# A gated attention and feed-forward block: result banks, rounding order, bias, gates and warm-up changed together

**Profiler page.** One profiled execution on the slowest core, in us unless ns is written; L12 is line 12 of the kernel. 1 busy time (PEld: TensorE's weight loads), 2 busy tenths in 40 slices (PEclk: granted clock), 3 DMA queues, 4 the chain that ended last, 5 costly groups with the idle time before them and its releaser, 6 DMA issues.

```text
span 130.7 us, 1995 instructions; the slowest of 8 cores (127.7 to 130.7 us)
## 1 busy us (share of the span) xinstructions
PE 119.7 (92%) x745; PEld 77.0 (59%) x745; DVE 109.1 (84%) x188; ACT 81.7 (62%) x112; POOL 19.3 (15%) x42
## 2 busy tenths in 40 slices
PE   3936999999999999999999997799999999999970
PEld 3924887657888777557677665444444444455530
DVE  2151952897999989999999999999999999999972
ACT  4053048889895999899999999499999300000000
POOL 2050370021300005599200000000000000000000
PEclk9995589999999999999999999999999999999998
DMA  2499899999999997000000000000000000800016
GB/s 38 89 402 259 279 256 350 326 287 369 359 332 321 350 363 205 8 0 5 0 0 0 5 0 0 0 0 5 0 0 0 0 3 1 320 5 0 0 68 253
DMA packets 5481, 17.17 MB, mean 131 GB/s; under 512 B 992, under 2 KB 1248, under 8 KB 4576
## 3 DMA queue, kind: packets, MB, share of 16 engines
q1 hardware_dynamic: 5184, 17.05, 39.9%
q10 hardware_dynamic: 288, 0.00, 0.1%
HBM read 14.95 MB, written 2.10 MB: 130 GB/s over the span
## 4 chain that ended last, share of the span: by engine, by line
PE 58%; DVE 24%; ACT 6%; DMA 5%; issue 3%; POOL 1%; DVEq 1%; SPq 0%; ACTq 0%
PE ps_h L353 13%; PE ps_o L364 11%; PE ps_o L410 8%; DVE hq L882 8%; PE ps_h L382 8%; PE ps_t L340 7%; DMA x<-x_dram 5%; DVE x L900 4%; PE ps_t L342 3%; PE ps_t L341 3%; DVE hq L889 3%; PE ps_t L326 3%; ACT habs L546 2%; ACT hid L530 2%; DVE hmax L842 2%
## 5 line engine op out<-in xcount | busy, mean ns | idle before, releaser
L410 PE MATMUL ps_o<-projT,hq 128*128 128x512 bf16 (+1 forms) x128 | 27.5, 366 | 0.0
L382 PE MATMUL ps_h<-xqT,fcT 128*128 128x512 bf16 x96 | 23.2, 379 | 0.7 <-ACT xqT L503 0.7
L410 PEld LDWEIGHTS ps_o<-projT,hq 128*128 128x128 bf16 x128 | 12.5, 98 | 13.0
L882 DVE TENSOR_TENSOR hq<-hid,hinv 128x1024 int16<-128x1024 f32 (+2 forms) x14 | 19.2, 1370 | 0.1
L353 PE MATMUL ps_h<-norm,ctx 128*128 128x256 f32 x64 | 17.1, 428 | 0.7 <-ACT norm L503 0.7
L546 ACT ACTIVATE habs<-hid 128x1024 bf16<-128x1024 bf16 x16 | 16.9, 1076 | 0.4
L530 ACT ACTIVATE hid<-ps_h,fc_bias 128x512 f32<-128x512 f32 x24 | 15.9, 694 | 1.4 <-PE ps_h L382 1.3
L353 PEld LDWEIGHTS ps_h<-norm,ctx 128*128 128x128 f32 x64 | 13.7, 218 | 3.7 <-ACT norm L503 1.1
L364 PE MATMUL ps_o<-ctx,act 128*128 128x512 f32 x32 | 15.2, 602 | 0.0
L340 PE MATMUL ps_t<-eye,fc_raw 128*128 128x128 f32 x64 | 15.1, 278 | 0.0
L382 PEld LDWEIGHTS ps_h<-xqT,fcT 128*128 128x128 bf16 x96 | 8.9, 98 | 10.2 <-ACT xqT L503 0.8
(11 more groups left out here) (88 smaller groups left out, 198.0 us busy)
## 6 DMA issues: line engine op xcount, KB each, us to landing
fc_raw<-w_fc_dram SPq DMA_DIRECT2D x3, 1024.0 KB, 27.8
x<-x_dram SPq DMA_DIRECT2D x8, 256.0 KB, 8.4
ctx<-cols_dram SPq DMA_DIRECT2D x4, 512.0 KB, 16.9
ctx<-rows_dram SPq DMA_DIRECT2D x4, 512.0 KB, 20.5
proj_front<-w_proj_dram SPq DMA_DIRECT2D x2, 1024.0 KB, 23.2
proj_tail<-w_proj_dram SPq DMA_DIRECT2D x2, 1024.0 KB, 27.4
out_dram<-x SPq DMA_DIRECT2D x7, 256.0 KB, 2.0
fc_raw<-w_fc_dram SPq DMA_DIRECT2D x2, 512.0 KB, 15.2
```

Source lines behind the costliest of these rows:

```text
L382: mm = pe.matmul(hidden_bank(g, t), fcT[:, k, t * P:(t + 1) * P], xqT[:, k, TOK * g:TOK * (g + 1)], start=(k == 0), stop=(k == KT - 1))
L410: mm = pe.matmul(result_bank(GT * g + m, at), hq[g][:, t, m * P:(m + 1) * P], projT[:, t, at], start=False, stop=(last and t == tiles[-1]))
L882: nc.vector.tensor_tensor(hq[g][:, at, :].bitcast(I16), hid[g][:, at, :], hinv[:].unsqueeze(1).broadcast_to([P, at.stop - at.start, TOK]), ...
```

**Old kernel.**

| what | value |
|---|---|
| time, median of 3 runs | 132.8 us (132.49 to 132.93) |
| time of the profiled execution | 132.87 us |
| its span, slowest core (5) | 130.7 us |
| spans of the 8 cores | 127.7 to 130.7 us |
| TensorE matmul busy | 119.7 us (92%) |
| VectorE busy | 109.1 us (84%) |
| ScalarE busy | 81.7 us (62%) |
| GpSimd busy | 19.3 us (15%) |
| read from and written to HBM | 14.95 and 2.10 MB |

**Reference program.**

```python
x = x + tanh(g_xattn[0]) * xattn(layernorm(x), ctx, ctx)   # h = x @ ctx.T, g = gelu(h, tanh form), g @ ctx
x = x + tanh(g_ffn[0]) * ffn(layernorm(x), w_fc, b_fc, w_proj, b_proj)

def lowprec_linear(x, w, b, m_bits, bk):
    xq = block_quant(x, m_bits, bk)     # blocks of 32 along K share the exponent of their largest magnitude
    wq = block_quant(w, m_bits, bk)     # and are rounded to 3 mantissa bits
    return jnp.einsum('bsk,nk->bsn', xq, wq) + b

def ffn(x, w_fc, b_fc, w_proj, b_proj):
    h = gelu(lowprec_linear(x, w_fc, b_fc, 3, 32))        # exact gelu
    return lowprec_linear(h, w_proj, b_proj, 3, 32)
# x, ctx (32, 256, 512); w_fc (2048, 512); w_proj (512, 2048); all float32
```

**Modification.**

- The results of the second group are accumulated in the two `ps_h` and two `ps_t` banks, which `fc` has left by then, and no longer in `ps_o`.
- The second group's hidden values are rounded in halves of its tokens: tiles 4 and 5 for all hidden tiles, then 6 and 7. `project` and `finish` follow in the same halves. The last result tile is no longer cut in two.
- The bias is not added by matmul: GpSimd multiplies it with the gate and two accumulating DMAs add it to `x` in SBUF.
- The gates are loaded to one partition and spread to all by a matmul with ones; before, a DMA spread them.
- The warm-up is 20 matmuls, the gate matmul, 36 matmuls, and 8 behind each of the first two transpositions (as many as 72 instead of 48).
- The loads, and the steps of all engines, stand in another order: the first weight tiles are loaded and transposed earlier, between the steps of the attention.

```diff
--- before.py
+++ after.py
@@ -36,7 +36,7 @@
 LN1_OF = {m: n for n, tiles in enumerate(LN1) for m in tiles}
 RING = 2
 FC_RING = 4
-WARM = 48
+WARM = (20, 36, 8)
 
 PROJ_CUTS = HT.bit_length() - 1
 FC_CUTS = BLK.bit_length() - 1
@@ -46,14 +46,17 @@
 STEP_TO_INVERSE = 254 << 7
 
 
-TURNS = ([("xn", n) for n in range(0, 8)] + [("fc", 0), ("xq", 0), ("fc", 1)] + [("xq", n) for n in range(1, 4)]
-         + [("fc", n) for n in range(2, 16)] + [("xq", n) for n in range(4, 8)])
+TURNS = ([("xn", n) for n in range(0, 3)]
+         + [("fc", 0), ("xn", 3), ("fc", 1), ("fc", 2), ("xn", 4), ("xn", 5), ("fc", 3), ("xn", 6), ("fc", 4), ("xn", 7)]
+         + [("xq", n) for n in range(0, 4)] + [("fc", n) for n in range(5, 16)] + [("xq", n) for n in range(4, 8)])
 TURN = {step: n for n, step in enumerate(TURNS)}
 
-ROUNDS = [[(0, 4), (4, 8), (8, 12), (12, 16)],
-          [(0, 1), (1, 2), (2, 3), (3, 4), (4, 6), (6, 8), (8, 10), (10, 12), (12, 14), (14, 16)]]
-
-BIAS_ROWS = (0, 64, 96)
+
+ROUNDS = [[(0, 4, 0, 4), (4, 8, 0, 4), (8, 12, 0, 4), (12, 16, 0, 4)],
...
@@ -179,14 +183,12 @@
             n = t % (2 if g == 0 else FC_RING)
             return ps_h[:, n, :] if n < 2 else ps_t[:, n - 2].rearrange("p k n -> p (k n)")
 
-        def result_parts(m):
-
-            return [slice(0, D)] if m < MT - 1 else [slice(0, D // 2), slice(D // 2, D)]
-
-        def result_bank(m, at):
-
-
-            return ps_h[:, 0, at] if m == MT - 1 and at.stop == D else ps_o[:, m % GT, at]
+        def result_bank(m):
+
+            if m < GT:
+                return ps_o[:, m, :]
+            n = m - GT
+            return ps_h[:, n, :] if n < 2 else ps_t[:, n - 2].rearrange("p k n -> p (k n)")
 
         def per_block(scales, tiles):
 
@@ -219,36 +221,35 @@
 
             load_x(0)
             load_x(1)
+            load_x(2)
+            load_cols(0)
+            load_fc(0)
             load_x(3)
+            load_x(4)
+            load_fc(1)
+            load_x(7)
+            load_rows(0)
+            load_x(5)
+            load_cols(1)
             load_x(6)
-            load_cols(0)
-            load_x(2)
-            load_x(4)
-            load_x(5)
-            load_rows(0)
-            load_x(7)
-            load_cols(1)
-            load_fc(0)
-            load_fc(1)
+            load_fc(2)
             load_rows(1)
-            load_fc(2)
+            load_proj(0)
             load_cols(2)
-            load_proj(0)
-            load_cols(3)
             load_proj(1)
+            load_fc(3)
             load_rows(2)
             load_proj(2)
-            load_fc(3)
-            load_proj(3)
-            load_rows(3)
+            load_cols(3)
             load_fc(4)
             load_biases()
+            load_rows(3)
+            load_proj(3)
             for m in range(MT):
-                for n, at in enumerate(result_parts(m)):
-                    sp.wait_ge(y_vector, m + n + 1)
-                    sp.dma_start(out_dram[m // MB, :, m % MB, at], x[:, m, at]).then_inc(y_out[m], 16)
+                sp.wait_ge(y_vector, m + 1)
+                sp.dma_start(out_dram[m // MB, :, m % MB, :], x[:, m, :]).then_inc(y_out[m], 16)
             for m in range(MT):
-                sp.wait_ge(y_out[m], 16 * len(result_parts(m)))
+                sp.wait_ge(y_out[m], 16)
 
 
         @block.gpsimd
...
@@ -279,18 +280,18 @@
                 pool.wait_ge(negated2, b + 1)
                 nc.gpsimd.tensor_tensor(shift2[:, at], shift2[:, at], rstd2[:, at], ALU.mult).then_inc(stat2_ready, 1)
 
-            def split_bias(n):
-
-                at = slice(BIAS_ROWS[n], P)
-                if n == 0:
-                    pool.wait_ge(bias_in, 32)
-                else:
-                    left = bias_rest if n > 1 else proj_bias
-                    pool.wait_ge(part_done, n)
-                    nc.gpsimd.tensor_tensor(bias_rest[at, :], left[at, :], bias_rows[at, :], ALU.subtract).then_inc(rest_done, 1)
-                    pool.wait_ge(rest_done, n)
-                left = bias_rest if n > 0 else proj_bias
-                nc.gpsimd.tensor_copy(bias_rows[at, :], left[at, :]).then_inc(part_done, 1)
+            def bias_times_gate():
+                pool.wait_ge(bias_in, 32)
+                pool.wait_ge(gate_ready, 1)
+                nc.gpsimd.tensor_scalar(y_bias[:], proj_bias[:], gate[:, 1:2], 0.0, ALU.mult, ALU.add).then_inc(y_bias_ready, 1)
+
+            def add_bias(g):
+                tiles = slice(GT * g, GT * (g + 1))
+                pool.wait_ge(y_bias_ready, 1)
+                pool.wait_ge(x2n_scalar, GT * (g + 1))
+                pool.wait_ge(bn2_done, GT * (g + 1))
+                nc.gpsimd.dma_start(x[:, tiles, :], y_bias[:].unsqueeze(1).broadcast_to([P, GT, D]),
+                                    accum_op=ALU.add).then_inc(bias_added[g], 16)
 
             nc.gpsimd.memset(eye[:], 0.0).then_inc(eye_zero, 1)
             pool.wait_ge(eye_zero, 1)
...
-
+            bias_times_gate()
+            add_bias(0)
+            add_bias(1)
 
         @block.tensor
...
@@ -383,78 +383,93 @@
                                    start=(k == 0), stop=(k == KT - 1))
                 mm.then_inc(h_ready, 1)
 
-            def start_result(tiles):
-
-                if tiles[0] == 0:
-                    pe.wait_ge(x2_ready, MT)
-                    pe.wait_ge(part_done, len(BIAS_ROWS))
-                    pe.wait_ge(rows_ready, len(BIAS_ROWS))
-                for m in tiles:
-                    if m >= GT:
-                        pe.wait_ge(y_vector, m - GT + 1)
-                    if m == MT - 1:
-                        pe.wait_ge(gelu_done, G * HT)
-                    for at in result_parts(m):
-                        pe.matmul(result_bank(m, at), add_rows[:], bias_rows[:, at], start=True, stop=False)
+            def wait_bank(m):
+
+                if m < GT:
+                    pe.wait_ge(x2_ready, GT + m + 1)
+                else:
+                    pe.wait_ge(gelu_done, HT + HT - FC_RING + m - GT + 1)
+
+            def multiply(g, n, m):
+                t, end, _, _ = ROUNDS[g][n]
+                for t in range(t, end):
+                    mm = pe.matmul(result_bank(GT * g + m), hq[g][:, t, m * P:(m + 1) * P], projT[:, t, :],
+                                   start=(t == 0), stop=(t == HT - 1))
+                return mm
 
             def project(g, n):
 
-                pe.wait_ge(hq_ready, len(ROUNDS[0]) * g + n + 1)
+                t, _, m, end = ROUNDS[g][n]
+                pe.wait_ge(hq_ready, ROUNDS_BEFORE[g] + n + 1)
                 if g == 0 and n == 0:
                     pe.wait_ge(proj_ready, 2)
-                tiles = range(*ROUNDS[g][n])
-                last = n == len(ROUNDS[g]) - 1
-                for m in range(GT):
-                    for at in result_parts(GT * g + m):
-                        for t in tiles:
-                            mm = pe.matmul(result_bank(GT * g + m, at), hq[g][:, t, m * P:(m + 1) * P], projT[:, t, at],
-                                           start=False, stop=(last and t == tiles[-1]))
-                        if last:
-                            mm.then_inc(y_ready, 1)
+                for m in range(m, end):
+                    if t == 0:
+                        wait_bank(GT * g + m)
+                    multiply(g, n, m)
+
+            def finish(m):
+
+                g = m // GT
+                n = [t == HT and m - GT * g < end for _, t, _, end in ROUNDS[g]].index(True)
+                pe.wait_ge(hq_ready, ROUNDS_BEFORE[g] + n + 1)
+                multiply(g, n, m - GT * g).then_inc(y_ready, 1)
+
+            def warm(count):
+                for _ in range(count):
+                    pe.matmul(ps_o[:, 0, :P], eye16[:], eye16[:], start=True, stop=True)
+
+            def spread_gates():
+                pe.wait_ge(ones_ready, 1)
+                pe.wait_ge(gate_in, 32)
+                pe.matmul(ps_h[:, 1, :2], ones[:], gates[:], start=True, stop=True).then_inc(gate_spread, 1)
 
             pe.wait_ge(eye16_ready, 1)
-            for _ in range(WARM):
-                pe.matmul(ps_o[:, 0, :P], eye16[:], eye16[:], start=True, stop=True)
+            warm(WARM[0])
+            spread_gates()
+            warm(WARM[1])
             turn("xn", 0)
+            warm(WARM[2])
             turn("xn", 1)
+            warm(WARM[2])
             scores(0)
             turn("xn", 2)
+            turn("fc", 0)
+            mix(0)
             turn("xn", 3)
-            mix(0)
+            turn("fc", 1)
+            mix(1)
             scores(1)
-            mix(1)
+            turn("fc", 2)
             turn("xn", 4)
+            mix(2)
             turn("xn", 5)
-            mix(2)
             mix(3)
+            turn("fc", 3)
+            scores(2)
             turn("xn", 6)
+            turn("fc", 4)
+            mix(4)
             turn("xn", 7)
-            scores(2)
-            turn("fc", 0)
+            mix(5)
             turn("xq", 0)
```

(201 more changed lines are left out.)

45 lines of the change are left out of this document (18 added, 27 removed).

**Estimate beforehand.** The prediction took TensorE (hardly a gap from 12 us) and VectorE (nearly full from 27 us) to bound the kernel together. 132.8 - 2.3 - 0.8 - 0.3 = 129.4 us, with 127.4 to 131.8 us in 8 of 10 cases.

**Effect.** The edit cost 4.0% of the run time.

The changed kernel took 138.2 us where the kernel before took 132.7 us: a ratio of 1.040, 95% interval 1.036 to 1.044. In two of its four executions two of the eight cores had a mean granted clock of 0.82 to 0.83 and the time was 150.5 and 151.5 us; the ratio leaves them out. Timed again beside the experiments, where the kernel before took 135.6 us, the change took 138.0 us: ratio 1.015 (1.011 to 1.019). So it is slower both times, by 5.5 and by 2.4 us, and it is the time of the kernel before that differs.

A forecast was written before the change was run, and what follows sets the result against it.

The forecast's parts named there:

- The start: Up to the first scores: longer warm-up and matmuls behind transpositions keep TensorE's clock up; 2.3 of 2.6 us counted.
- way to the slow side: Ahead of the first mix: context rows land 2.4 us later, TensorE idles, its clock drops; 134.0 us; slower: chance 0.09.
- all slower cases together: Whole kernel: slower by over 0.3%, chance 0.09.
- The middle: Mid-kernel, where ScalarE is the limit: group 0's four bias matmuls go, 0.3 us less.
- The end: Second group: no wait for group 0's banks, VectorE's 0.82 us wait for the last result goes; 0.8 us counted.
- The bias by accumulating DMA: Accumulating DMAs that add the bias: some 40 us of slack, so they cost nothing.

**Why the prediction was wrong.**

**The main cause.** The forecast was 129.4 us; the kernel took 138.2 us, and 132.7 us before. The main cause is the new order of loads and steps ahead of the first group's scales. With that order alone put back, and all the rest of the change kept, the kernel took 133.4 us beside 135.7 us for the kernel before; the change took 138.0 us beside 135.6 us. The order is worth 4.6 us there; where the kernel before takes 132.7 us, it wasn't put back. In the slowest cores' traces VectorE has the scales of the first group at 91.4 us in the change, at 84.9 us in the kernel before and at 84.8 us with the old order put back; what is late there is late at the end. The change is late in each of its eight cores (87.1 to 91.4 us, against 81.9 to 84.9 us), and in each VectorE waits 3.5 to 5.0 us for ScalarE just ahead of the scales, for 0.3 us before.

**The start: the clock came back as foretold, but the order took the saving away.** This step said that the longer warm-up would keep the first scores at full clock, for 2.3 us. They took 3.72 us for 6.18. With warm-up and gate matmul alone the kernel took 133.5 us beside 135.7 us, 2.2 us less (ratio 0.971 to 0.995). Where the kernel before takes 132.7 us that wasn't measured, and the saving may be less: the four cores of that kernel that kept a clock of 0.99 to 1.00 needed 128.7 to 129.6 us, 1.1 to 2.0 us under the slowest core before (130.7 us). The prediction had read the full size of the saving from two cores at full clock, of 127.7 and 127.9 us; a third core before, whose first scores also took 3.72 us, needed 129.2 us. In the change the context rows of the first mix are queued 0.75 MB later, and the mix began at 18.5 us, against 18.9 us before; with the old order and the longer warm-up it began at 15.5 us. So 0.4 us of the 2.3 us reached the mix. The prediction named this as its way to the slow side, with 134.0 us, but gave all slower cases together 9 in 100. Its own figure for the delay, 2.4 us from 0.75 MB at 0.3 MB/us, was near the 3.0 us by which the mix came later than in the old order, and it outweighed the saving already.

**The middle: the step that failed.** The prediction counted 0.3 us there, for bias matmuls that go, and gave the reordered steps between 20 and 85 us no term, though it called ScalarE the limit of mid-kernel. The first mix began 0.4 us sooner than before and the first group's scales came 6.5 us later, so 6.9 us were lost between the two. In the slowest core ScalarE was busy between 50 and 67 us for 11.1 us and not 16.4: it waited 1.6 us for the last projection weights, 2.1 us for the first hidden tile behind the last batch's mix, and 2.0 us for GpSimd's scales of the last normalization, which stands ahead of two finished hidden tiles in its fixed list. From 67 us on it has hardly a gap (busy for 19.1 of 19.6 us), so nothing is caught up. In the other seven cores it was busy for 12.1 to 14.3 us, against 16.2 to 16.8 us before, so there a part of the lag is older. The 2.0 to 2.5 us for the last normalization's scales are in all eight. Moving that one normalization behind two gelus gave some 1.3 us back (136.7 us). That these waits make up the rest of the loss is read from the traces and not shown by a run.

**What looked like the cause and wasn't.** In the profiled core TensorE stood still for 2.3 us for the last context rows and then needed 5.4 us for 3.7 us of matmuls. With rows that had long landed in their place the kernel took 138.3 us, no less. In six of the eight cores of the change the mix took 3.7 us anyway, and these cores were late too. Several waits stand side by side there; where this one alone was taken away, ScalarE still waited 2.2 us for the last normalization's scales.

**The end: the mechanism right, the figure in part by luck.** The prediction said 0.8 us, for a second group that no longer waits for banks and a VectorE that no longer waits 0.82 us for the last result. That wait is gone. Behind the second group's scales VectorE needed 20.8 us for 22.1, 1.3 us less, since its steps also take 20.2 us for 20.6; and the last output, no longer cut in two, took 0.5 us more to end. Neither had a term, and they cancel: 0.8 us net. The short end shows in the kernel with the old order, too (20.9 us), but there the two groups' scales are 22.0 us apart and not 21.1, and the kernel gains nothing by it: 133.4 us, and 133.5 us with the new warm-up and gates alone.

**The bias by accumulating DMA: no cost seen.** It was said to cost nothing. The kernel with the old order has both DMAs, the new banks and the rounding in halves, and took 133.4 us; the one with only the new warm-up and gates took 133.5 us. So the three together cost nothing that shows, and the DMAs alone hardly more than the 0.8 us that the end should have given. The 0.3 us for the four bias matmuls in mid-kernel can't be made out.

**What stays open.** How the 4.6 us divide between loads and steps isn't known. New loads with old steps took 155.0 us and old loads with new steps 158.8 us, both with a long stall at the start and a clock of 0.81 behind it, which says only that the lists belong together. Of ScalarE's three waits, the one behind the last batch's mix and the one for the last normalization were taken away one at a time; the one for the projection weights never was, and no run takes away all three within the new order and leaves TensorE's steps alone. How the 5.5 us of the first measurement divide isn't known, as all parts were timed on other chips. Nor is it known why the kernel before takes 132.8 us on one chip and 135.7 us on another, while the change takes 138 us both times. It goes with the granted clock: the slowest cores of the kernel before had some 0.97 in the one case and 0.95 in the other, and in the traces from the chips where it takes 135.6 or 135.7 us the clock of several cores is 0.84 to 0.89 between 24 and 40 us, where the first traces of both kernels have 0.97 to 1.00.

**What to carry to other kernels.**

Where every engine has a fixed list of steps, a new order of loads and steps is a change of its own and wants a term of its own: work out from the bytes ahead of it when each load lands, and add up the waits of the engine that has no gaps later on. A saving ahead of a wait for a load is lost in that wait. Look at all cores before you name a cause: a stall of the slowest one may be in few others. And a stall that is plain to see is tested by taking away what it waits for before it is called the cause; a step is put back in its old place only with all that it waits for.

**What the runs showed of the hardware.**

**A clock that stayed low.** In the two kernels that pair the loads of one version with the steps of the other, TensorE stood for 7.8 and 9.2 us before 24 us. In the first, with the new loads and the old steps, the granted clock was 0.69 on average between 12 and 24 us, and then 0.80 to 0.81 until the end, though TensorE had hardly a gap; the kernel before took 132.8 us in the same rounds. In most executions all eight cores had 0.81 to 0.83; in three of nine cores 6 and 7 had about 0.95 and needed 137.7 to 140.0 us, where the six others needed 151.0 to 156.7 us. That the stall brings the low clock on isn't shown, only that it lies ahead of it. The Trainium skill, page "TensorE: Matmul & The Clock Gate", section "Seeing it yourself", tells of a peak-current limiter that takes a whole die to 13/16 of the clock (0.8125) once three of its cores run dense matmuls. The level in these traces is the same. The condition isn't borne out: in the kernel before TensorE is busy for 92% of the span in the slowest of eight cores, and all eight were granted 0.97 to 1.00 in the profiled execution. A whole die is borne out in part: with the new warm-up and gates alone cores 0 to 3 had 0.84 to 0.85 between 24 and 40 us and cores 4 to 7 had 1.00, but in the executions just told, and in two of the change (150.5 and 151.5 us), two cores of a die had another clock than its other two.

**A tiny GpSimd instruction as long as VectorE's beside it.** Timeline of the change, core 2, first GpSimd, then VectorE:

```profile
36.08 0.19 POOL L275 TENSOR_SCALAR rstd<-mv 128x2 f32<-128x2 f32 x1 [5.74 <-DVE mv L716]
...
60.77 2.14 POOL L275 TENSOR_SCALAR rstd<-mv 128x2 f32<-128x2 f32 x1 [12.84 <-DVE mv L716]
62.99 1.06 POOL L276 TENSOR_SCALAR shift<-mv 128x2 f32<-128x2 f32 x1
```

```profile
60.60 2.26 DVE L839 TENSOR_TENSOR projT<-proj_front,pinv 128x2048 int16<-128x2048 f32 x1
62.77 3.16 DVE L800 TENSOR_TENSOR projT<-projT 128x2048 bf16<-128x2048 bf16 x4
```

GpSimd's instruction at 60.77 us starts 0.17 us behind VectorE's and ends with it, at 62.9 us; the same instruction took 0.19 us at 36.1 us. It took 2.14 us in all eight cores. The four instructions to the scales took 4.2 us from 60.8 us on, and 1.8 us from 36.1 us on, so this is part of why ScalarE waited for the scales. By the Trainium skill, page "SBUF — State Buffer", section "🔬 SBUF: two separate sides", VectorE and GpSimd share one pair of ports under an exclusive lock, which a VectorE instruction with two inputs from SBUF holds for its whole length against a GpSimd instruction that reads SBUF. The rows agree: VectorE's instruction has two such inputs, and GpSimd's reads one.
